# Two graph layers on one core: the output ahead of the residual of h, freeing its banks row tile by row tile, and z of half 1 behind the values

## The diff under test

VectorE's `output` runs ahead of the residual of the step before, instead of behind it; each of its four row tiles raises `out_ready` by one (before: the last one alone), the store waits for four, and the first `values` of a half waits for each bank by itself. The z of half 1 go from place 2 of step 1 and place 1 of step 2 to place 3 of step 1 and place 2 of step 2.

```diff
--- before.py
+++ after.py
@@ -23,7 +23,7 @@
 SIDE = {(6, 1): ("y", 1, 0), (6, 3): ("y", 1, 1), (8, 1): ("h", 1, 0), (8, 3): ("h", 1, 1),
         (9, 3): ("v", 1, 0), (10, 3): ("v", 1, 1), (11, 2): ("z", 1, 0), (12, 1): ("z", 1, 1),
         (12, 3): ("v", 1, 2), (13, 2): ("v", 1, 3), (14, 1): ("y", 1, 2), (14, 3): ("y", 1, 3),
-        (0, 1): ("h", 0, 2), (0, 3): ("h", 0, 3), (1, 2): ("z", 0, 2), (2, 1): ("z", 0, 3),
+        (0, 1): ("h", 0, 2), (0, 3): ("h", 0, 3), (1, 3): ("z", 0, 2), (2, 2): ("z", 0, 3),
         (3, 1): ("v", 0, 4), (4, 1): ("v", 0, 5), (4, 3): ("v", 0, 6), (5, 2): ("v", 0, 7)}
 
 
@@ -261,7 +261,7 @@
 
             def store(a, c):
                 s = x_tile(a, QT * c)
-                sp.wait_ge(out_ready, nth(NC, a, c))
+                sp.wait_ge(out_ready, nth(NC, a, c, QT))
                 for g in (0, 2, 1, 3):
                     sp.dma_start(out_v[a, c, g], xs[R * g:R * g + R, s:s + QT]).then_inc(stored, 16)
 
@@ -651,9 +651,8 @@
                 dve.wait_ge(rinv1_ready, nth(NC, a, c))
                 for r in range(QT):
                     s = x_tile(a, QT * c + r)
-                    ins = dve.scalar_tensor_tensor(xs[:, s], att[:, r, 0:C], rinv1[:, r:r + 1],
-                                                   xs[:, s], ALU.mult, ALU.add)
-                ins.then_inc(out_ready, 1)
+                    dve.scalar_tensor_tensor(xs[:, s], att[:, r, 0:C], rinv1[:, r:r + 1],
+                                             xs[:, s], ALU.mult, ALU.add).then_inc(out_ready, 1)
 
             links = [0]
 
@@ -738,11 +737,11 @@
 
             for b in range(B):
                 for t in range(TILES):
-                    side_lo(side_at(b, t - 1, 3))
                     if t == 1 and b > 0:
                         output(b - 1, 1)
                     if t == (10 if b == B - 1 else 9):
                         output(b, 0)
+                    side_lo(side_at(b, t - 1, 3))
                     dve.wait_ge(exp_ready, nth(TILES, b, t))
                     dve.wait_ge(a_t_ready, nth(TILES, b, t))
                     dve.wait_ge(p_lo_ready, nth(TILES, b, t - 2))
@@ -845,8 +844,6 @@
 
             def values(b, t):
                 kt, w = t % KT, weight_buf(b, t)
-                if kt == 0:
-                    pe.wait_ge(out_ready, nth(NC, b, t // KT - 1))
                 if b == 0 and t == 0:
                     pe.wait_ge(z_lo_ready, nth(4, b, 1))
                     pe.wait_ge(x1_ready, nth(4, b, 3))
@@ -854,6 +851,10 @@
                 pe.wait_ge(p_lo_ready, nth(TILES, b, t))
                 for r in range(QT):
                     q = slice(P * r, P * r + P)
+                    if kt == 0:
+
+                        pe.wait_ge(out_ready, max(nth(NC, b, t // KT - 1, QT) - QT + r + 1, 0)
+                                   if b + t else 0)
                     mm = three(att[:, r, 0:VW], hi[:, w, q], lo[:, w, q],
                                v_hi[:, kt], v_lo[:, kt], kt == 0, kt == KT - 1)
                 mm.then_inc(pv_done, 1)
```

## What the kernel has to compute

```python
# x: (8, 1024, 256), adj: (8, 1024, 1024), all float32
h = relu(layernorm(x))
x = x + (adj @ (h @ W + b)) / adj.sum(-1, keepdims=True)
h = relu(layernorm(x))
q, k, v = h @ Wq.T + bq, h @ Wk.T + bk, h @ Wv.T + bv
w = adj * exp(q @ k.T)
x = x + (w / w.sum(-1, keepdims=True)) @ v
```

## Where the time went without the edit

| | |
|---|---|
| median of 3 runs | 758.92 us (758.85 to 760.65) |
| profiled execution | 759.33 us, span 757.5 us |
| PE (matmul) busy | 713.4 us, 94% |
| PEld (weight load) busy | 623.4 us, 82% |
| DVE, ACT, POOL busy | 461.8, 474.8, 462.1 us (61 to 63%) |
| mean granted TensorE clock | 0.99 of full speed |

### Profiler output for the unedited kernel

One profiled execution on the slowest core, in us unless ns is written; L12 is line 12 of the kernel. 1 busy time (PEld: TensorE's weight loads), 2 busy tenths in 40 slices (PEclk: granted clock), 3 DMA queues, 4 the chain that ended last, 5 costly groups with the idle time before them and its releaser, 6 DMA issues.

```text
span 757.5 us, 12412 instructions
## 1 busy us (share of the span) xinstructions
PE 713.4 (94%) x4216; PEld 623.4 (82%) x4216; DVE 461.8 (61%) x1122; ACT 474.8 (63%) x858; POOL 462.1 (61%) x423
## 2 busy tenths in 40 slices
PE   1887799999999999999999999999999999999996
PEld 1676689788888889888897989888897989888796
DVE  4566657665666667666666756666667665645432
ACT  4428567667676766757776676667766677645442
POOL 2656666757666666756676576657666665753442
PEclk9989899999999999999999999999999999999999
DMA  9755655425663346524754155634455236110111
GB/s 241 151 122 139 141 133 144 115 55 123 156 167 84 78 124 159 137 61 113 175 136 129 36 140 140 167 84 98 119 150 136 56 84 168 57 29 0 29 28 29
DMA packets 99518, 83.92 MB, mean 111 GB/s; under 512 B 8576, under 2 KB 91776, under 8 KB 99456
## 3 DMA queue, kind: packets, MB, share of 16 engines
q1 hardware_dynamic: 96768, 81.56, 44.0%
q10 hardware_dynamic: 2688, 1.57, 0.8%
HBM read 74.71 MB, written 8.39 MB: 110 GB/s over the span
## 4 chain that ended last, share of the span: by engine, by line
PE 75%; DVE 9%; ACT 6%; issue 6%; POOL 3%; DVEq 0%; ACTq 0%; DMA 0%; POOLq 0%
PE att L769 7%; PE att L771 7%; PE att L770 7%; PE agg L769 6%; PE agg L771 6%; PE agg L770 6%; PE bank_s L769 6%; PE bank_s L771 6%; PE bank_s L770 6%; PE bank_t L769 6%; PE bank_t L771 5%; PE bank_t L770 5%; DVE a_t L582 2%; ACT nat L434 2%; DVE pf L749 2%
## 5 line engine op out<-in xcount | busy, mean ns | idle before, releaser
L402 POOL TENSOR_TENSOR lo<-pf,hi 128x512 fp32r<-128x512 f32 x128 | 165.6, 1294 | 204.8 <-ACT hi L541 204.8
L339 POOL TENSOR_TENSOR lo<-a_t,hi 128x512 fp32r<-128x512 f32 x128 | 165.4, 1293 | 30.8 <-ACT hi L440 29.2
L769 PE MATMUL att<-v_hi,hi 128*128 128x258 f32 x512 | 144.9, 283 | 3.3 <-DVE xs L654 3.3
L749 DVE TENSOR_TENSOR pf<-bank_s,a_t 128x512 f32<-128x512 f32 x118 | 81.3, 689 | 106.0 <-ACT bank_s L532 106.0
L771 PE MATMUL att<-v_hi,lo 128*128 128x258 f32 x512 | 144.3, 282 | 0.0
L770 PE MATMUL att<-v_lo,hi 128*128 128x256 f32 x512 | 144.0, 281 | 0.0
L532 ACT ACTIVATE bank_s<-bank_s,gk 128x512 f32<-128x512 f32 x118 | 78.0, 661 | 94.7 <-PE bank_s L771 93.7
L541 ACT ACTIVATE hi<-pf 128x512 fp32r<-128x512 f32 x128 | 80.7, 630 | 71.0 <-DVE pf L749 69.6
L769 PE MATMUL agg<-hi,h_hi 128*128 128x512 f32 x256 | 104.3, 407 | 2.8 <-POOL lo L339 2.8
L440 ACT ACTIVATE hi<-a_t 128x512 fp32r<-128x512 f32 x128 | 80.9, 632 | 39.5 <-PE agg L771 25.9
L769 PEld LDWEIGHTS att<-v_hi,hi 128*128 128x128 f32 x512 | 96.3, 188 | 10.3 <-DVE xs L654 6.3
(11 more groups left out here) (150 smaller groups left out, 1424.4 us busy)
## 6 DMA issues: line engine op xcount, KB each, us to landing
rows<-in_adj_dram SPq DMA_DIRECT2D x124, 256.0 KB, 4.6
nat<-in_adj_dram SPq DMA_DIRECT2D x240, 128.0 KB, 2.7
out_dram<-xs SPq DMA_DIRECT2D x64, 128.0 KB, 2.2
xs<-in_x_dram SPq DMA_DIRECT2D x60, 128.0 KB, 5.0
rows<-in_adj_dram ACTq DMA_DIRECT2D x4, 256.0 KB, 8.1
xs<-in_x_dram ACTq DMA_DIRECT2D x4, 128.0 KB, 5.1
xs<-in_L_gnn_W_dram SPq DMA_DIRECT2D x1, 256.0 KB, 7.4
xs<-in_L_gnn_Wq_w_dram SPq DMA_DIRECT2D x1, 256.0 KB, 6.8
```

What stands on the lines that cost most here:

```text
L339: pool.tensor_tensor(lo[:, 2 + n % 2], a_t[:, n % RING], hi[:, 2 + n % 2], ALU.subtract).then_inc(a_lo_ready, 1)
L402: pool.tensor_tensor(lo[:, w], pf[:, t % 2], hi[:, w], ALU.subtract).then_inc(p_lo_ready, 1)
L749: dve.tensor_tensor(pf[:, t % 2], score_bank(b, t), a_t[:, (TILES * b + t) % RING], ALU.mult).then_inc(p_ready, 1)
L769: pe.matmul(dst, l_hi, r_hi, start=start, stop=False)
```

## Timing with the edit

The kernel now needs 1.0% less time.

The kernel got faster: 752.37 us (751.81 to 753.72, 6 runs) against 759.1 us (758.82 to 761.01, 6 runs) before, ratio 0.9899, 95% interval 0.9886 to 0.9913.

The account below looks back on a forecast made before the run. TensorE was taken to bound the kernel, busy 713.4 of 757.5 us; 758.9 - 4.4 (wait for the output) - 0.7 (moving z) = 753.8 us, range 750.5 to 757.5.

Parts of the forecast that it names:

- the stop in step 9: Aggregation's weight load waiting for the output, seven times, 6.3 us together; removing it gains 3.3 to 6.3 us, say 4.4.
- moving z: Both z of half 1 go behind the values; of 3.6 us of load waits for z residuals, about 0.7 us gained.
- TensorE sets the time: TensorE busy 713.4 of 757.5 us near full clock; only a wait stopping it in the steady state is worth anything.
- The output will be early enough: With the output first, the first bank is free 0.8 us sooner by order, 1.2 us more by row tiles, covering the wait.
- The wait for the residual of the values two steps later keeps its size: z of half 0 waits for the values at 234.57 us; its chain's score product comes about 0.7 us sooner, so gain stays.
- The residual of h, put back: On VectorE, behind the output, the residual of h ends 0.8 us later, about 2 us ahead of its reader.
- The feared way to a slower kernel: z of half 1 ahead of the next exponential delays eight products by 1 us: 8 us lost, 762.5 us; slower given 0.06.

## Afterwards

### Why the prediction was right

The main cause: in step 9 of the images but the last, the output of half 0 no longer stands behind the residual of h (`ht_lo`) on VectorE. That moves two things at once, the moment at which TensorE's bank comes free and the score product (`pf`) behind the output, from which ScalarE and VectorE go on to the residual of the values (`v_lo`) that TensorE waits for in step 11. With this swap alone, for half 0 only, the kernel took 753.82 us against 760.53 us of the kernel before on the same chip, ratio 0.9916 (0.9899 to 0.9932); the whole change has 0.9899 (0.9886 to 0.9913). In the traces an image takes 87.90 us before, 87.17 us with the swap and 87.03 us with the whole change.

The forecast was a gain of 5.1 us, 4.4 for the stop in step 9 and 0.7 for moving z; 6.7 us were measured (759.1 to 752.37). In the traces the first measured 5.1 us and all the rest of the change 1.5 us.

- *TensorE sets the time and the wait for the output in step 9 is its cost: right.* The seven waits, 6.3 us of weight loads, are gone. They were priced at 4.4 us. With the swap alone, the trace between step 8 of image 0 and the end is 5.1 us shorter (628.79 - 623.74), so the term was 0.7 us too small: an image gains 0.73 us, where the 4.4 us stood for 0.63. The timed runs put the swap at 5.2 to 7.7 us (the interval of the ratio). The gain lies between the two rows that bounded it, 0.47 us in which no matmul ran and 0.9 us in which no load did, and the trace of before already held it: the starts of the matmuls around the stop lie 1.08 us apart there and 0.34 us after the change, 0.74 us less.
- *The output will be early enough thanks to the order (0.8 us) and to the row tiles (1.2 us more): the credit for the row tiles was wrong at this place, and the order was undervalued.* After the change the fourth row tile ends at 220.69 us and TensorE loads at 221.60 us. The row tiles were not needed. The order alone brought the output forward by 1.67 us (222.06 to 219.03, less the 1.36 us by which this image ran earlier already): the 0.8 us covers the stretch from 221.25 to 222.06 us, and the 0.99 us for which VectorE had waited on ScalarE ahead of it was named but not counted. Alone the row tiles did remove the wait in step 9, and the kernel took 759.83 against 760.53 us, ratio 0.9991 (0.9979 to 1.0004): nothing that can be told from none.
- *The wait for the residual of the values two steps later keeps its size, because the chain to it moves too: right, and it is the point that decides.* The wait for `v_lo` was 6.7 us in six waits before and 6.7 us after. Where only the bank was freed earlier, and VectorE's order stayed, it grew to 10.6 us, from 1.12 to 1.75 us in image 1, and swallowed the gain. In six of seven images TensorE merely stood later; in the seventh, where no such wait follows, the freed bank alone gave 0.72 us. In the whole change the score product of step 9 came 2.30 us earlier by the clock of the trace (223.64 to 221.34) while the residual of h in the step before came 1.36 us earlier (218.95 to 217.59), so the chain gained 0.94 us; that is more than TensorE gained, and in step 10 VectorE stood 0.20 us for the exponential. Both sides had to move, and the smaller move counts.
- *The residual of h, put back, ends 0.8 us later and still about 2 us ahead of its reader: right for half 0, and not asked for half 1.* In step 9 it ends at 221.28 us after the change, and the small product v loads at 223.15 us. In step 1, where the output of half 1 moves ahead in the same way, the reader is z: with both outputs ahead and z at its old place, z stood for the residual of h 7.8 us in seven waits, and the kernel took 759.86 us, ratio 0.9988 (0.9969 to 1.0007).
- *Moving z is a small extra of 0.7 us, because its residual gets more time: not shown in this form, and the role of the move was missed.* The waits for a residual of z did fall from 3.6 to 0.6 us, but they fell to the same 0.6 us with both outputs ahead and z not moved. By the split of the traces the whole change is 1.5 us ahead of the swap for half 0 alone. Of that, 0.69 us lies in the last image, where the second z stood 1.80 us for the first and now stands 0.61 us, while the first stands 0.94 us for the residual of h instead of 0.44; the end is as short without the move (100.10 us with both outputs ahead, 100.06 us with the whole change). The rest, 0.14 us for each of six images, belongs to half 1's output, the moved z and the row tiles together; z moved by itself was not run. In the timed runs the 1.5 us do not stand clear, since the intervals overlap. What the move does is make room for the swap of half 1: with it the kernel of both outputs ahead went from 759.86 to 755.79 us, ratio 0.9933 (0.9918 to 0.9948). And the move needs the row tiles: without them, in that run, the values, which now come sooner, stood 0.54 us an image for the last row tile, and only with them the ratio is 0.9899.
- *The feared way to a slower kernel, z's high part ahead of the exponential in step 2, did not come.* In image 1 the score product of that step began at 271.07 us, 2.02 us earlier than before, in an image that by then ran 2.08 us earlier.

What stays open: how the 1.5 us beyond the swap for half 0 divide among half 1's output, z and the row tiles; why with the row tiles alone an image is still 0.09 us shorter, though the wait for `v_lo` took most of the gain back; and the set-up, which differs from execution to execution, with the transposes of h in step 8 of image 0 between 128.24 us and 133.75 us in the six traces, a spread that was not followed up.

### What to carry to other kernels

Before a wait of the bounding engine is priced, look for its next wait and ask whether the chain that ends there moves as well: freeing the bank alone turned 0.9 us in step 9 into 0.63 us more in step 11. On an in-order helper engine, put what is ready ahead of what still waits for a third engine, and then check each reader of the work that was put back, since it may have no slack. An edit that gains nothing as a whole can hold a part that does: both outputs ahead gave 0.9988, the one of half 0 alone 0.9916, because the other made a new wait. And a wait can be priced from the starts of the instructions on both sides of it, which gave 0.74 us here where the idle time gave 0.47 us.

### What the runs showed of the hardware that was not expected

VectorE's subtraction for the low part of the layer-0 input, 128x256 with both inputs in SBUF, took between 0.38 and 1.50 us, and 0.38 to 0.43 us where GpSimd was idle beside it. Timelines of VectorE and of GpSimd after the change:

```profile
224.53 1.08 DVE L559 TENSOR_TENSOR h_lo<-hf,h_hi 128x256 fp32r<-128x256 f32 x1 [1.75 <-ACT h_hi L426]
...
230.50 1.50 DVE L559 TENSOR_TENSOR h_lo<-hf,h_hi 128x256 fp32r<-128x256 f32 x1 [1.40 <-ACT h_hi L426]
```

```profile
224.02 1.30 POOL L339 TENSOR_TENSOR lo<-a_t,hi 128x512 fp32r<-128x512 f32 x1
...
230.43 1.29 POOL L339 TENSOR_TENSOR lo<-a_t,hi 128x512 fp32r<-128x512 f32 x1
```

Both times a GpSimd subtraction of 1.3 us had begun just before, and VectorE's ended 0.29 and 0.28 us after GpSimd's (225.61 against 225.32, 232.00 against 231.72), as if it had only run once that was over. The Trainium skill, "SBUF — State Buffer", section "SBUF: two separate sides", says that a VectorE instruction with two SBUF inputs and a GpSimd instruction that reads SBUF exclude each other on a shared port pair for the whole instruction, and that the first to start keeps it; these rows agree. The second of them lies on the chain to the residual of the values, and TensorE still stands 1.12 us at its end in six images. Whether another order on GpSimd would give that back was not tried.
